# Score products in four column groups, and loads issued one after another, in a top-k attention kernel

## The edit

Every score product is made as four products of 32 keys, each in its own group of 32 columns of TensorE, as key tile 14 had it. In the loads of queries from the second chunk on, and in those of keys and values from the second sequence on, each load is issued when the one before it has landed.

```diff
     def load_queries(self, sp, q_parts, dst, loaded, chunk):
-        for rows, src in stacked(dst, q_parts, 0, slice(0, HEADS), bass.ds(chunk * CHUNK, CHUNK)):
+        for n, (rows, src) in enumerate(stacked(dst, q_parts, 0, slice(0, HEADS), bass.ds(chunk * CHUNK, CHUNK))):
+            if chunk > 0 and n > 0:
+                sp.wait_ge(loaded, 16 * (len(PAIRS) * (chunk // 2) + n))
             sp.dma_start(rows, src).then_inc(loaded, 16)
...
                 heads = slice(4 * q, 4 * q + 4)
-                for dst, src in stacked(keys[:, heads], k_parts, 1, heads, bass.ds(b * SEQ, SEQ)):
+                landed = 16 * QUAD_LOADS * b
+                for n, (dst, src) in enumerate(stacked(keys[:, heads], k_parts, 1, heads, bass.ds(b * SEQ, SEQ))):
+                    if b > 0 and n > 0:
+                        pool.wait_ge(keys_loaded[q], landed + 16 * n)
                     pool.dma_start(dst, src).then_inc(keys_loaded[q], 16)
-                for j, to, n, at, first, tiles in VALUE_LOADS:
+                for i, (j, to, n, at, first, tiles) in enumerate(VALUE_LOADS):
+                    if b > 0:
+                        pool.wait_ge(keys_loaded[q], landed + 16 * (len(PAIRS) + i))
                     src = (to + j * BLOCK) % P if first < ASSOC_TILES else to
                     pool.dma_start(v_sb[to:to + n, q, j, at * V_COLS:(at + tiles) * V_COLS],
...
                                 head = 4 * q + 2 * half + j
-                                if kt == ASSOC_TILES - 1:
-                                    for c in range(BLOCKS):
-                                        at = key_block(head, kt, c) * BLOCK
-                                        mm = nc.tensor.matmul(score_bank(turn, j)[c * BLOCK:(c + 1) * BLOCK, :],
-                                                              keys[0:ROWS, head, at:at + BLOCK], queries[u][0:ROWS, head, :],
-                                                              start=True, stop=kt >= ASSOC_TILES)
-                                else:
-                                    at = key_block(head, kt, 0) * BLOCK
-                                    mm = nc.tensor.matmul(score_bank(turn, j)[:, :], keys[0:ROWS, head, at:at + P],
-                                                          queries[u][0:ROWS, head, :], start=True, stop=kt >= ASSOC_TILES)
+                                for c in range(BLOCKS):
+                                    at = key_block(head, kt, c) * BLOCK
+                                    mm = nc.tensor.matmul(score_bank(turn, j)[c * BLOCK:(c + 1) * BLOCK, :],
+                                                          keys[0:ROWS, head, at:at + BLOCK], queries[u][0:ROWS, head, :],
+                                                          start=True, stop=kt >= ASSOC_TILES)
```

## The computation

```
xn = layernorm(x)
q, k, v = heads(xn @ wq.T + bq), heads(xn @ wk.T + bk), heads(xn @ wv.T + bv)
idx_scores = relu((xn @ wqi.T + bqi) @ (xn[:, :A] @ wki.T + bki).T)       # A = 1920
top_idx = top_k(idx_scores, 64)
scores = concat(q . k[top_idx] / 4, q . k[A:] / 4)                        # the window is causal
out = softmax(scores) @ concat(v[top_idx], v[A:])
x + (out @ wo.T + bo) + ffn(xn)                                           # ffn: 256 -> 64 -> 64 x 16 -> 64 -> 256
```

## The kernel as it stood

| what | before |
|---|---|
| median of 3 runs | 3337.27 us (3335.37 to 3337.88) |
| profiled execution: its own time | 3332.28 us |
| its span | 3330.0 us |
| mean granted TensorE clock | 0.981 |
| TensorE matmul busy | 3146.4 us, 94% of the span, 32,826 instructions |
| TensorE weight loads busy | 1030.5 us, 31% |
| VectorE busy | 2701.1 us, 81% |
| ScalarE busy | 2451.8 us, 74% |
| score products of 128 keys (L1243) | 3,840, busy 1002.6 us |
| value products (L1185) | 8,192, busy 1081.3 us |
| mask products (L1146) | 15,360, busy 419.9 us |
| exponentials (L990) | 2,048, busy 1981.7 us, mean 1022 ns |

### Profiler output for the unedited kernel

The page is one execution under the profiler, slowest core; times in us unless marked ns, Lnnn a source line. Parts: engine busy times, 40 slices in busy tenths (PEclk is TensorE's granted clock), DMA queues, the critical chain, the costliest instruction groups (busy, mean ns, idle before and its releaser), DMA issues.

```text
span 3330.0 us, 74008 instructions
## 1 busy us (share of the span) xinstructions
PE 3146.4 (94%) x32826; PEld 1030.5 (31%) x32826; DVE 2701.1 (81%) x2541; ACT 2451.8 (74%) x2735; POOL 343.2 (10%) x491
## 2 busy tenths in 40 slices
PE   6788876999999999999999999999999999999998
PEld 3344431232322323232323232323232232323222
DVE  3399875989898988989898989898989898998400
ACT  4455535878778787878787878787877878787876
POOL 2333343000000220000001210000002200000000
PEclk9899987999999999999999999999999999999999
DMA  4544457020202450201104430202024502020000
GB/s 119 134 126 126 125 128 96 3 35 3 28 21 28 61 74 15 29 9 19 25 14 55 61 54 7 32 3 35 14 28 61 80 9 29 9 28 9 9 14 8
DMA packets 158244, 147.10 MB, mean 44 GB/s; under 512 B 53331, under 2 KB 147542, under 8 KB 157910
## 3 DMA queue, kind: packets, MB, share of 16 engines
q1 hardware_dynamic: 139766, 104.24, 15.0%
q0 software_dynamic: 16256, 37.64, 8.3%
q10 hardware_dynamic: 1888, 0.28, 0.1%
HBM read 86.26 MB, written 55.05 MB: 42 GB/s over the span
## 4 chain that ended last, share of the span: by engine, by line
PE 65%; ACT 10%; DVE 7%; issue 3%; DMA 0%; SPq 0%; DVEq 0%
PE outs L1185 23%; PE scores L1243 23%; PE scores L1146 9%; ACT probs L990 7%; PE scores L1135 4%; ACT masks L247 2%; PE misc L1117 2%; PE misc L1174 2%; DVE index_scores L260 2%; DVE top L258 2%; DVE maxima L1008 2%; DVE left_out L264 1%; PE misc L1160 1%; PE misc L1166 1%; PE misc L231 1%
## 5 line engine op out<-in xcount | busy, mean ns | idle before, releaser
L990 ACT ACTIVATE probs<-scores 128x1024 f32<-128x1024 f32 x2048 | 1981.7, 1022 | 597.0 <-PE scores L1146 568.7
L258 DVE MAX8 top<-index_scores 128x8 f32<-128x1920 f32 x512 | 1104.1, 2156 | 10.1 <-issue 0.9
L1185 PE MATMUL outs<-probs,v_sb 128*17 128x512 f32 x8192 | 1081.3, 599 | 20.7 <-ACT probs L990 12.5
L260 DVE MATCH_REPLACE8 index_scores<-top,index_scores 128x1920 f32<-128x1920 f32 x512 | 1097.0, 2143 | 0.0
L1243 PE MATMUL scores<-queries,keys 99*128 99x512 bf16 x3840 | 1002.6, 383 | 25.8 <-DMA queries<-shift_parts 21.3
L1243 PEld LDWEIGHTS scores<-queries,keys 99*128 99x128 bf16 x3840 | 297.3, 98 | 1065.1 <-ACT probs L990 449.8
L1146 PE MATMUL scores<-masks,exclude_diag 32*32 32x512 bf16 x15360 | 419.9, 385 | 6.5 <-issue 6.5
L1146 PEld LDWEIGHTS scores<-masks,exclude_diag 32*32 32x32 bf16 x15360 | 132.4, 87 | 416.8 <-issue 416.7
L1008 DVE TENSOR_REDUCE maxima<-misc 128x4 f32<-128x512 f32 x256 | 174.5, 682 | 71.9 <-PE misc L1117 71.9
L1185 PEld LDWEIGHTS outs<-probs,v_sb 128*17 128x17 f32 x8192 | 136.7, 95 | 283.6 <-issue 150.9
L1027 DVE RECIPROCAL inverse<-misc 128x16 f32<-128x16 f32 x64 | 15.9, 248 | 214.2 <-PE misc L1160 214.2
(11 more groups left out here) (109 smaller groups left out, 1701.3 us busy)
## 6 DMA issues: line engine op xcount, KB each, us to landing
queries<-q_parts SPq DMA_DIRECT2D x96, 256.0 KB, 9.6
keys<-k_parts POOLq DMA_DIRECT2D x96, 256.0 KB, 11.3
q_parts<-parts SPq DMA_DIRECT2D x32, 384.0 KB, 2.7
k_parts<-parts SPq DMA_DIRECT2D x32, 384.0 KB, 2.7
x_in<-in_L_attn_x_dram SPq DMA_DIRECT2D x18, 512.0 KB, 3.8
values<-v_out SPq DMA_DIRECT2D x16, 544.0 KB, 5.8
residual<-res SPq DMA_DIRECT2D x16, 512.0 KB, 3.0
y<-residual SPq DMA_DIRECT2D x16, 512.0 KB, 3.9
```

Of the source, the lines that this page charges most:

```text
L258: self.nc.vector.max(self.top8[:, :], self.index_scores[p][:, :]).then_inc(self.topk_step, 1)
L260: self.nc.vector.match_replace(self.index_scores[p][:, :], self.top8[:, :], self.index_scores[p][:, :], -1.0)\
L990: nc.scalar.activation(probs[s % 2][:, 2 * h:2 * h + 2], scores[:, buf * 2 * CHUNK:(buf + 1) * 2 * CHUNK] .rearrange("p (a s) -> p a s", a ...
L1185: mm = nc.tensor.matmul(outs[32 * j:32 * j + V_COLS, :], v_sb[:, q, j, kt * V_COLS:(kt + 1) * V_COLS], probs[s % 2][:, j], start=kt == 0, ...
```

## Expected

TensorE was taken to set the attention stage's pace, with VectorE next. From 3337 us, 85 off for the cut and 30 added for serial loads gave 3282, with the last key tile 3275 us; range 3225 to 3335 us.

## Timing with the edit

The kernel now needs 2.2% less time.

The changed kernel takes 3261.94 us (median of 4 runs, 3257.38 to 3267.49) against 3337.57 us before: a ratio of 0.978, 95% interval 0.9765 to 0.9795, so 76 us less.

What follows compares the result with a forecast made beforehand.

Steps and rivals of the forecast that it cites:

- the sum: Whole kernel: 3337 - 85 + 30 = 3282 us; with a little for the last key tile, 3275 us.
- The changeover: Attention steps, value product to score product: cheaper when both use 32-column groups, 0.10 us in each of 960 steps.
- What of it reaches the end: Attention stage: of 96 us saved on TensorE's steps, 85 us were taken to shorten the kernel.
- the last key tile: Key tile already cut, with no mask products behind it: may give some more, 64 steps x 0.1 us.
- VectorE's room: Attention chunks: VectorE needs 152 us and small gaps of a roughly 159 us chunk, which limits the gain.
- The serial loads: Keys and values at batch changes: loads issued one after another cost 15 us at two changes, 30 us.
- How late the loads are: Batch changes: a quad's loads need 58 to 71 us, so the fourth quad lands 0 to 44 us late.
- buffer time: Key and value buffers come free every 40 us, so the fourth quad must land by 240 us.
- The query loads: Six at 5.3 us take 32 us; the first window product comes after about 38 us, so they hide.

## Afterwards

### Why the sum came close, and which of its steps was wrong

The main cause of the 76 us gain is that one changeover of TensorE per step is gone, 0.12 us at the start of the score product in 960 of 1,024 steps, and that the loads issued one at a time keep TensorE's instructions coming in time, so that the longer instruction stream doesn't lose it again. Neither half does it alone in this size: with the loads spaced and the products whole the kernel took 3320.6 us, with the products cut and the loads in bursts 3385.3, with both 3261.9, against 3334 to 3338 before.

**The changeover: right.** The prediction read from the one key tile that was already cut that its score product starts 0.86 us after the value product instead of 0.98, since both work in groups of 32 columns. With one of the four products of a step cut, the early start stayed and the 0.12 us came back between the cut product and the whole ones; with two products of 64 columns the start stayed at 0.98. So the width must be that of the neighbour. The Trainium skill, page "TensorEngine Tiling (Array Packing)", section "Key Properties", says that a change of tiling mode drains the TensorE; this trace agrees in that a change costs time, 0.11 to 0.12 us.

**What of it reaches the end: mis-sized.** The prediction took 0.10 us from each of 960 steps, 96 us, let 85 reach the end and added 7 for the last key tile. Under equal, spaced loads the cut is worth 3320.6 - 3261.9 = 59 us. In the two traces 14 chunks differ by 55 us. The way from value product to score product is 91 us shorter in all, and the score products take 10 us more. The last key tile of each quad gains nothing: behind its score product 6 us come back, as the changeover then stands before a window product (0.98 us against 0.87, 28 times) or TensorE waits for ScalarE (28 times). The other 20 us are mostly longer waits for VectorE and ScalarE, which have the same work in shorter steps. The prediction had also read VectorE's room wrong: it took 152 us of work in a chunk of 159, where the trace has 157.5 us of work in a chunk of 175.5 before and 170.7 after.

**The serial loads: wrong in sign, and the step that failed.** The prediction booked them as a cost, 30 us, and gave them no benefit. They are worth 13.5 us in the kernel with whole products (3334.1 to 3320.6) and 123 us with cut ones (3385.3 to 3261.9). In the traces of the two kernels with cut products 14 chunks differ by 120 us. With the loads in bursts TensorE stood still 28 times in them, 79 us, up to 6.3 us at a time and in 27 of the 28 with no semaphore to wait for; in the changed kernel the same kind of row has 6 us, of which 3 are waits for data. And the clock was granted at 0.50 (1.2 GHz) for 96 us of them, which loses 48, against 3 us in the changed kernel; after one stop of 3 us it was nearly 7 us. The two, 73 and 46 us, make up the difference. With the keys' and values' loads in bursts and the queries' spaced the kernel took 3318 us, so the two kinds share the harm, 56 and 67 us.

What TensorE lacks in these stops is its next instructions. They come by DMA too, in packets of 16,384 bytes, and the cut lengthens the stream from 4.41 to 5.88 MB. With cut products and bursts such a packet started every 7.9 us in the median. All 28 stops ended 1.2 to 1.8 us after the end of one that had started 9.4 to 17.8 us after the packet before it. Of the 19 packets that started 12.3 us or more after the one before, 18 went with a stop; most of those that were less late didn't. The same holds for the 13 stops with only the keys' and values' loads in bursts (1.3 to 1.9 us) and for the 6 of the kernel before (1.4 to 1.7 us), which is why spaced loads helped there too. The two waits for data in the changed kernel don't fit it, at 3.4 and 5.7 us. The Trainium skill, page "Runtime: NRT & Kernel Launch", section "Instruction fetch mechanics", has each engine's sequencer fetch its stream over its own DMA queue in blocks of 16 KiB; this trace agrees, 5.88 MB in 359 packets. It calls the cost of crossing a block's boundary mostly hidden, which held for the spaced loads and failed by 79 us for the bursts.

A late packet itself took at most 2 us, so what is late is its start. In the stop at 1442.7 to 1445.7 us the packets started at 1429.0 and 1442.6, and the packets of the loads ran almost without a break until 1443. That the instruction packet stood behind those of the loads is inferred from this and from the stops going away with spaced loads; no row shows a packet waiting. A kernel with whole products and as many instructions as the cut, the rest being waits that are always met, had 28.7 us of such stops at places without padding against 6.5 before, with the same products and bytes, so the products' being cut isn't needed for them.

**How late the loads are: the arithmetic was right, the weight wasn't.** At a change of sequence the keys and values of each quad (four heads, 19 loads) are loaded anew. The prediction had a quad's loads at 58 to 71 us and the fourth quad 0 to 44 us late, and booked 15 us at each of two changes. They took 61 to 68 us per quad, and the fourth landed 251 us after the first was released, 0.9 and 2.2 us late at two sequence changes and in time at the third. The prediction's buffer time was too short: a chunk took 170.7 us, not the 160 it had assumed, so that the deadline lay at about 250 us and not 240. The query loads hid, as it said: the six landed 24 to 32 us after the first was issued, and the next window product came 44 us or more after it.

So the sum, 3275 us against 3262 measured, came close by luck, since two errors nearly cancelled: 33 us too much for the cut (85 and 7 for the last key tile, against 59), and 44 us too little for the loads (30 us of cost where 13.5 us of gain stood). Had the change been the cut alone, the same reasoning would have given about 3245 us, where 3385 was measured.

### What to carry to other kernels

Where neighbouring products on TensorE use different tile widths, each change costs about a tenth of a microsecond, and cutting the wider one to its neighbour's width takes that out, though only if it covers everything between two changeovers. A change that adds instructions must be weighed together with the kernel's bursts of loads: look in the trace for waits named "issue" in the middle of a run of equal instructions some 10 to 20 us after a burst, and space the loads if there is slack until they are needed. The mark that tells such a stop from a wait for data is a packet of the instruction queue that comes late and ends one to two us before TensorE goes on. Spacing is limited by that slack, here used up to the last microsecond, so a shorter chunk or one more load per quad would turn it into a wait for data.

### What the runs showed of the hardware

- A stop of TensorE of 3 us was followed by nearly 7 us at a granted clock of 0.50, where the clock had been 1.00; it about doubled the price of the stop.
- TensorE's instructions come in DMA packets of 16,384 bytes. With cut products and the loads in bursts all 28 stops ended 1.2 to 1.8 us after the end of a packet that had started 9.4 to 17.8 us after the one before it, where 7.9 us is the median.
- Query loads of 256 KB, six issued within 4 us, landed in a median of 10 to 11 us each, and issued one at a time in 4.1 us (queries) and 4.8 us (keys); an 8.5 KB load alone took 1.9 us from issue to landing.
- Waits of TensorE that are always met aren't free: with 23,040 instructions of waits added (twelve waits in six instructions ahead of each whole score product) the kernel took 3949 us instead of 3338, at most 27 ns each, as some of the 611 us are stops.
- Four score products of 99 x 32 weights in four column groups take as long as one of 99 x 128: 0.98 us for sixteen, 0.97 for four.
